# A decoder's two mixtures of experts: the steps before the expert tiles placed inside the cross attention that makes the rows

## The edit

The mixture pass is split. `shared_mixture` holds what outlives the attention (rows, 8 experts' weights, bias rows, tile table). Norm, affine, turning, logits, choice, ranks, gates and the indirect DMAs become steps in slots of the cross attention pass, whose slots run on to 188 in the first pass and 185 in the second, where they ended at 138; so do the splitting of the first 8 experts' weights and the constants. The groups of rows that are ranked together are (8, 8, 4, 4, 4, 4) instead of (4, 4, 8, 8, 8). The row's first norm moves from DVE to ACT; in the first mixture the second norm is derived from the first's variance, and at the end the residual rows are fetched from DRAM instead of kept. The top choice is made by maximum, comparison and minimum of a number, in place of the top-8 instructions. The second cross attention stores its rows nowhere but in the shared tile. `expert_pass` is what is left: it begins with the load of the first tile.

```diff
+def cross_attention_pass(nc, tag, src, ctx_src, mask_src, dst, w, k, scale, mix):
...
+    GROUPS = ((0, 8), (8, 8), (16, 4), (20, 4), (24, 4), (28, 4))
+    NGRP, GMAX = len(GROUPS), 8
+    TURN, LOGIT, RANK = (26, 29, 36) if normed else (23, 26, 33)
+    APART = 4 // top
+    REGION = S * B if planned else CAP1
...
+        slot_items = {at: (i, what, n) for i, (at, what, n) in enumerate(work)}
+        number = {(what, n): i for i, (_, what, n) in enumerate(work)}
+
         FIRST, LAST = ITEM_SLOT[0], NU + 6
-        slot_items = {16 * n + at: (n, m) for n in range(NQUAD) for m, at in enumerate(ITEM_SLOT)}
-
...
+                        sp.dma_start(to, frm).then_inc(s_rlate, 16)
...
+                    sp.wait_ge(s_b1h, 1)
+                    sp.dma_start(mix.b1p[0:1, :].rearrange("q (p c) -> q p c", p=P), b1h[:]).then_inc(s_b1p, 16)
+                    sp.wait_ge(s_b1l, 1)
+                    sp.dma_start(mix.b1p[32:33, :].rearrange("q (p c) -> q p c", p=P), b1l[:]).then_inc(s_b1p, 16)
...
+            sp.wait_ge(s_c2p, 16)
+            for g in range(NGRP):
+                sp.wait_ge(s_sent[g], 16 * top * GROUPS[g][1])
 
         @block.tensor
...
+            def emptied(i):
+
+                if i < 0:
+                    return
+                _, what, n = work[i]
+                if what == "v":
+                    pe.wait_ge(s_v, n + 1)
+                elif what == "rows":
+                    pe.wait_ge(s_rT, n + 1)
+                elif what == "logits":
+                    pe.wait_ge(s_logit, n + 1)
+                elif what == "ranks":
+                    pe.wait_ge(s_rank, n + 1)
+                else:
+                    pe.wait_ge(s_low, highs_before(n, ITEMS.index(what)) + 1)
+
...
@@ -230,15 +424,42 @@
                     pe.wait_ge(s_low, highs_before(n, 0) + 1)
                 elif what == "q0":
                     pe.wait_ge(s_low, highs_before(n, 5) + 1)
+                elif what == "rows":
+                    if normed:
+                        pe.wait_ge(s_affine, n + 1)
+                    else:
+                        pe.wait_ge(s_ln, 4 * n + 4)
+                elif what == "logits":
...
+                elif what == "rows":
+                    for b in range(QUAD):
+                        mm = nc.tensor.transpose(out[:, b * P:(b + 1) * P], rows[:, 0, (4 * n + b) % RING, 0:D], ident[:])
...
+            def constant_products():
+
+                pe.wait_ge(s_el, PIECES)
...
                     attend(t - 2)
                 if 0 <= t + LA < NU:
@@ -330,6 +566,11 @@
                     row = row_at(t, late)
                     if row is not None:
                         step(row)
+                if normed and t == 16 * (NQUAD - 1) + 20:
...
+            def norm(row):
+                act.wait_ge(s_rstd, 3 * row + 3)
+                if normed:
+                    wait(act, s_out[row % NXO], 16 * (row // NXO))
+                    wait(act, s_renorm, row // 4)
+                    to = xout[row % NXO][:, 0, :]
+                else:
+                    to = rows[:, 0, row, 0:D]
+                nc.scalar.activation(to, ysum[row % 2][:], ACT.Identity, scale=rstd[row // 4 % 2][:, row % 4:row % 4 + 1],
+                                     bias=nmr[row % 2][:]).then_inc(s_ln, 1)
+
+            def renorm(n):
+
+                act.wait_ge(s_r2, 2 * n + 2)
+                act.wait_ge(s_ln, 4 * n + 4)
+                wait(act, s_affine, n - 1)
+                for b in range(QUAD):
+                    ins = nc.scalar.activation(xkeep[n % 2][:, b, :], xout[b % NXO][:, 0, :], ACT.Copy, scale=rstd2[:, b:b + 1])
+                ins.then_inc(s_renorm, 1)
...
+            def copy_rows(n):
+
+                act.wait_ge(s_affine, n + 1)
+                r = ring(4 * n, QUAD)
+                nc.scalar.copy(rows[:, 1, r, 0:D], rows[:, 0, r, 0:D]).then_inc(s_rows, 1)
+
+            def expert_high(n):
+                act.wait_ge(s_ws[n % NST], 16 * (n // NST) + 16)
+                nc.scalar.copy(piece(n)[1], wstage[n % NST][:]).then_inc(s_eh, 1)
+
...
-                nc.gpsimd.tensor_scalar(veps[:], mv[row % 2][:, 1:2], LN_EPS, None, ALU.add).then_inc(s_rstd, 1)
-                pool.wait_ge(s_rstd, 2 * row + 1)
-                nc.gpsimd.tensor_tensor(rstd[:], veps[:], expo[:, 0:1], ALU.pow).then_inc(s_rstd, 1)
...
+            def second_root(n):
+
+                pool.wait_ge(s_ratio, n + 1)
+                wait(pool, s_renorm, n)
+                nc.gpsimd.tensor_scalar(reps[:], ratio[:], LN_EPS, None, ALU.add).then_inc(s_r2, 1)
+                pool.wait_ge(s_r2, 2 * n + 1)
+                nc.gpsimd.tensor_tensor(rstd2[:], reps[:], expo[:], ALU.pow).then_inc(s_r2, 1)
...
+            def send_row(g, i):
+                b0, size = GROUPS[g]
+                b, t = b0 + i // top, i % top
+                if i == 0:
+                    pool.wait_ge(s_slot, g + 1)
+                    pool.wait_ge(s_gate, g + 1)
+                    if normed:
+                        pool.wait_ge(s_rows, last_quad(g) + 1)
+                    pool.wait_ge(s_ids, last_quad(g) + 1)
+                pool.indirect_dma_start(mix.slots, bass.IndirectOffsetOnAxis(ap=send[:, b, t:t + 1], axis=0),
+                                        rows[:, t, b % RING, :], None, bounds_check=NSLOT - 1,
+                                        oob_is_err=False).then_inc(s_sent[g], 16)
+
+            sends = {}
+            for g, (b0, size) in enumerate(GROUPS):
+                for i in range(top * size):
+                    sends.setdefault(16 * last_quad(g) + RANK + 2 + APART * i, []).append((g, i))
 
             pool.wait_ge(s_late, 16 * 4)
-            for t in range(FIRST, LAST + 4):
+            for t in range(FIRST, END):
                 if t in slot_items:
-                    n, m = slot_items[t]
-                    if ITEMS[m] == "xT" and masked:
+                    _, what, n = slot_items[t]
+                    if what == "xT" and masked:
                         mask(n)
-                    if ITEMS[m] == "q3":
+                    if what == "q3":
                         residual(n)
                 row = row_at(t, 8)
...
                 if 0 <= t + LA - 1 < NU:
                     less_max(t + LA - 1)
+                n = quad_at(t, 30)
+                if n is not None:
+                    name_rows(n)
+                n = quad_at(t, 22)
...
@@ -493,27 +866,163 @@
                 n, b = row // 4, row % 4
...
+            def variance_ratio(n):
+
+                dve.wait_ge(s_rstd, 3 * (4 * n + 4))
+                wait(dve, s_r2, 2 * n)
+                link(nc.vector.tensor_tensor(ratio[:], mv[n % 2][:, :, 1], rstd[n % 2][:], ALU.mult))
+                nc.vector.tensor_tensor(ratio[:], ratio[:], rstd[n % 2][:], ALU.mult).then_inc(s_ratio, 1)
+
+            def affine(n):
+
+                dve.wait_ge(s_renorm, n + 1)
+                g = sent_before(n)
+                if g is not None:
+                    dve.wait_ge(s_sent[g], 16 * top * GROUPS[g][1])
+                if n == 0:
+                    dve.wait_ge(s_rconst, NRC)
+                i = n % 2
+                link(nc.vector.tensor_tensor(xkeep[i][:], xkeep[i][:], gamma[:].to_broadcast([P, QUAD, D]), ALU.mult))
+                nc.vector.tensor_tensor(rows[:, 0, ring(4 * n, QUAD), 0:D], xkeep[i][:], beta[:].to_broadcast([P, QUAD, D]),
+                                        ALU.add).then_inc(s_affine, 1)
+
+            def choose(g):
+
...
+                l, eq = logit[:, 0:size, :], equal[:, 0:size, :]
+                dve.wait_ge(s_logit, last_quad(g) + 1)
+                for t in range(top):
+                    at = l if t == 0 else more_l[:, 0:size, :]
+                    if t:
+                        link(nc.vector.scalar_tensor_tensor(out=at, in0=hot[0][:, 0:size, :], scalar=-1e30, in1=l,
+                                                            op0=ALU.mult, op1=ALU.add))
+                    link(nc.vector.tensor_reduce(peaks[:, 0:size, t:t + 1], at, AX.X, ALU.max))
+                    link(nc.vector.tensor_tensor(eq, at, over(peaks[:, 0:size, t:t + 1]), ALU.is_equal))
+                    link(nc.vector.tensor_tensor(eq, eq, over(iotam[:]), ALU.mult))
...
+            def count_rows(g):
+
+                size = GROUPS[g][1]
...
+            def place_of(g):
+                b0, size = GROUPS[g]
+                i = number["ranks", g]
+                r, got_ranks = ranks[:, 0:size, :], prj[i % 2][:, 0:size * E].rearrange("p (b e) -> p b e", e=E)
+                dve.wait_ge(s_item, i + 1)
+                if planned:
+                    for t in range(top):
+                        ins = nc.vector.tensor_tensor(hot[t][:, 0:size, :], got_ranks, hot[t][:, 0:size, :], ALU.mult)
+                    ins.then_inc(s_rank, 1)
+                    dve.wait_ge(s_rank, g + 1)
+                    for t in range(top):
```

(170 more changed lines are left out.)

884 lines of the change are left out of this document (350 added, 534 removed).

## What the kernel has to compute

```python
x = _layernorm(x + _L0_attn_ref(x, ...))      # own attention
x = _layernorm(x + _L0_xattn_ref(x, ctx_1024, mask, ...))
x = _layernorm(x + _L0_ffn_ref(x, ...))
x = _layernorm(x + _L1_attn_ref(x))           # attention over positions
x = _layernorm(x + _L1_xattn_ref(x, ctx_1024, ctx_1024, ...))
x = _layernorm(x + _L1_ffn_ref(x, ...))

def _L0_ffn_ref(x, gamma, beta, Wr, br, W1, b1, W2, b2):   # 8 experts, K = 2
    xn = (x - mu) * jax.lax.rsqrt(var + LN_EPS) * gamma + beta
    probs = jax.nn.softmax(xn @ Wr + br, axis=-1)
    scores, idx = jax.lax.top_k(probs, K)
    # expert: relu(xn @ W1_e + b1_e) @ W2_e + b2_e
    c = jnp.einsum('ef,efh->eh', jax.nn.relu(b1), W2) + b2
    output = jnp.sum(scores[..., None] * (sel_full - c[idx] + c.sum(axis=0)), axis=2)
    return x + output

def _L1_ffn_ref(x, Wg, bg, W1, b1, W2, b2):                # 16 experts, one each
    cap = -(-n_tok // n_exp)
    score = jax.nn.softmax(xf @ Wg + bg, axis=-1)
    gate, idx = jnp.max(score, axis=-1), jnp.argmax(score, axis=-1)
    pos = ...  # rank of the row among the rows of its expert, in order
    out = jnp.where((pos < cap)[:, None], y[idx, pos] * gate[:, None], 0.0)
```

## Baseline

| | us |
|---|---|
| time, median of 3 executions | 1715.3 (1713.28 to 1718.82) |
| time of the profiled execution | 1716.12 |
| span of the profiled execution | 1714.3 |
| PE busy | 1319.3 (77%) |
| DVE busy | 1056.7 (62%) |
| POOL busy | 923.8 (54%) |
| ACT busy | 826.8 (48%) |
| mean granted clock of TensorE | 0.883 |

### Profiler output for the unedited kernel

How to read it: one execution, slowest core, us unless ns; L and a number is a source line. 1 busy time by engine, 2 the same in 40 slices (tenths; PEclk the granted TensorE clock), 3 DMA queues, 4 the chain that set the end, 5 groups by cost and what they waited for, 6 DMA issues and landing times. The chain is left out here.

```text
span 1714.3 us, 37631 instructions
## 1 busy us (share of the span) xinstructions
PE 1319.3 (77%) x12497; PEld 927.8 (54%) x12497; DVE 1056.7 (62%) x2677; ACT 826.8 (48%) x2355; POOL 923.8 (54%) x1082
## 2 busy tenths in 40 slices
PE   5999999999998699999622199942469999943490
PEld 2666666766776356555422189932435555532380
DVE  5666666666642577777557256643757787737464
ACT  2566666666666455555333034423346666523243
POOL 4656656656653766666557735542254444434344
PEclk9999999999999799999955599975779999965795
DMA  4333333332110311110033122234231111032323
GB/s 179 140 138 142 140 142 136 146 135 85 72 37 9 84 38 50 44 39 22 20 102 98 52 71 72 79 87 121 52 80 48 42 42 34 23 100 93 118 76 106
DMA packets 181103, 141.06 MB, mean 82 GB/s; under 512 B 62950, under 2 KB 141077, under 8 KB 180915
## 3 DMA queue, kind: packets, MB, share of 16 engines
q1 hardware_dynamic: 174260, 126.72, 23.7%
q0 software_dynamic: 6656, 11.94, 2.1%
HBM read 49.74 MB, written 48.64 MB: 57 GB/s over the span
## 5 line engine op out<-in xcount | busy, mean ns | idle before, releaser
L873 POOL TENSOR_TENSOR own_pn<-own_p,own_recip 128x512 f32<-128x512 f32 x128 | 133.1, 1040 | 182.4 <-DVE own_recip L924 182.3
L475 DVE TENSOR_REDUCE cross_negmax<-cross_scores 128x4 f32<-128x512 f32 x256 | 175.4, 686 | 57.3 <-PE cross_scores L266 52.7
L832 ACT ACTIVATE own_p<-own_scores,own_negmax 128x128 f32<-128x128 f32 x512 | 182.2, 375 | 5.2 <-DVE own_negmax L930 5.2
L364 ACT ACTIVATE cross_pt<-cross_scoresT 128x512 f32<-128x512 f32 x256 | 152.1, 595 | 57.2 <-PE cross_scoresT L277 56.7
L1520 POOL DMA_INDIRECT results<-mix_yo,mix_xg x112 | 109.4, 977 | 123.3 <-DVE mix_yo L1762 104.4
L358 ACT ACTIVATE cross_high<-cross_proj,cross_low_bias,cross_low_rows 128x512 f16<-128x512 f32 x128 | 99.5, 777 | 128.8 <-PE cross_proj L219 128.5
L825 ACT COPY own_pt<-own_turned 128x512 f32<-128x512 f32 x128 | 75.0, 586 | 168.2 <-PE own_turned L736 168.2
L727 PE MATMUL own_scores<-own_k,own_q 64*128 64x128 f32 x1024 | 147.9, 285 | 0.0
L276 PE MATMUL cross_scoresT<-cross_identb,cross_less 128*128 128x128 bf16 x1024 | 141.9, 219 | 2.7 <-POOL cross_less L412 1.9
L277 PE MATMUL cross_scoresT<-cross_q,cross_kblock 128*128 128x128 f16 x1024 | 141.8, 219 | 0.0
L727 PEld LDWEIGHTS own_scores<-own_k,own_q 64*128 64x128 f32 x1024 | 123.4, 187 | 32.7 <-issue 32.7
(11 more groups left out here) (282 smaller groups left out, 3915.8 us busy)
## 6 DMA issues: line engine op xcount, KB each, us to landing
own_swapped<-own_crossed SPq DMA_DIRECT2D x256, 128.0 KB, 2.0
slots<-own_unused SPq DMA_DIRECT2D x76, 260.0 KB
mix_stage<-in_mix_w SPq DMA_DIRECT2D x48, 256.0 KB, 2.9
cross_kblock<-cross_krows SPq DMA_DIRECT2D x256, 32.0 KB, 1.9
mix_xg<-slots SPq DMA_DIRECT2D x56, 130.0 KB, 2.3
mix_got<-results SPq DMA_DIRECT2D x24, 256.0 KB, 3.4
cross_cin<-in_ctx SPq DMA_DIRECT2D x16, 256.0 KB, 3.0
cross_xin<-after SPq DMA_DIRECT2D x16, 256.0 KB, 3.5
```

The lines of the kernel that those rows point to most:

```text
L364: nc.scalar.activation(pt[u % 3][:], stp[u % 2][:], ACT.Exp, scale=scale).then_inc(s_exp, 1)
L475: nc.vector.tensor_reduce(negmax[u % NB][:], scp[u % 2][:].rearrange("p (h t) -> p h t", h=HU), AX.X, ALU.max, negate=True).then_inc(s_max, 1)
L832: ins = nc.scalar.activation(p[i][:, j, :], scp[i][:, j * P:(j + 1) * P], ACT.Exp, scale=1.0, bias=negmax[i][:, j:j + 1], accum_out=total[ ...
L873: nc.gpsimd.tensor_tensor(pn[i][:], p[i][:], recip[i][:].unsqueeze(2).to_broadcast([P, HU, P]), ALU.mult)\
```

## Expected

Ahead of the expert tiles a serial stage was taken to bound the kernel, and PE the passes. 1715 - 95 - 60 (stages) + 25 + 14 (passes) + 5 (residual fetch) = 1604 us, between 1565 and 1655 eight times in ten.

## On the chip

New time over old: 0.9488, so faster.

The kernel after takes 1627.5 us (median of 4, 1625.29 to 1628.67) against 1715.4 us, a ratio of 0.9488 with a 95% interval of 0.9474 to 0.9502: 88 us or 5.1% faster. The forecast was 1604 us in a range of 1565 to 1655. The profiled execution of after took 1625.29 us, its span is 1623.2 us.

What follows compares the result with a forecast made beforehand.

Steps and rivals of the forecast that it cites:

- Main cause: Serial stage from the last row's rstd to the first expert tile, 137 and 86 us: 95 and 60 us are removed.
- What had to stay behind the last row: Last group's norms, turn, logits, choice, ranks, sends, landing, release and first load, estimated at 42 and 26 us.
- The second pass: Second cross attention pass: 14 us added for work moved into it, with 24 sends and no mask.
- The combination of the first mixture: Combining stage of the first mixture, 54 us before: fetching the residual again adds 5 us.
- I add 25 us to the first pass: First cross attention pass: 25 us added for overlapping sends, held-up mask-minus-peak, DVE's linked bursts and PE's extra work.
- POOL's 169 us and 61 us of sends: First pass: 48 of 64 sends run in the loop, 61 us of POOL; with 169 it stays under 260.
- DVE's 196 and 40: First pass: DVE, busy 196 of 260 us, gains some 40 us net in bursts of linked small steps.
- POOL's mask-minus-peak: First pass: each send on POOL holds up a mask-minus-peak that PE waits for; no separate size given.
- the 12 that were forecast: First pass: PE gains about 12 us from the work moved into it.

## Review

### Why the prediction was right, with one term far too small

**Main cause, right.** The kernel is 88 us faster because two stages in which no cross attention and no expert tile ran are nearly gone. From the last row's rstd to the first expert tile it was 137.2 us and is 36.1 in the first mixture, 86.0 and 22.0 in the second: 165 us less, where 155 were forecast (95 and 60). What had to stay behind the last row was estimated at 42 and 26 us and measured at 36 and 22. With the second cross attention and mixture changed alone the kernel took 1653.7 us against 1716.8 before: 63 us of the gain lie in the second pair and 25 in the first. In the two traces they are 60 and 31.

**The second pass, right.** Its growth was put at 14 us and is 15.3 us. The combination of the first mixture, with a third tensor to fetch, was put at 5 us; tiles and combination together grew by 2.8 us, the combination alone, from the last down product to the first product of the next pass, by 3.2 (55.6 to 58.8).

**The first pass, mis-sized.** The failed step of the forecast reads: "I add 25 us to the first pass". It grew by 67.5 us (64.3 between DVE's first and last maximum of scores, the stretch that all prices below are for). The forecast reasoned that POOL's 169 us and 61 us of sends stay under 260 us, and DVE's 196 and 40 as well, so only collisions would cost. The busy totals were foretold well: DVE went from 195.5 to 238.3 us, POOL from 168.5 to 238.6. The forecast also named a wait that did grow: PE's for POOL's mask-minus-peak, from 1.0 to 23.0 us. It did not name the one for DVE's steps of the attention, from 6.5 to 23.6 us. What was wrong is the belief that the idle time of an engine in a pass of this kind can be filled at small cost. In this kernel every engine serves its slots in program order, and PE takes turns with DVE and POOL in every unit. The runs put these prices on the pieces:

| taken out of the first pass's loop | engine time out, us | pass shorter by, us |
|---|---|---|
| the choice, four groups | DVE 9.7 busy | 11.0 |
| the affine step | DVE 13.7 busy | 9.5 |
| 27 of the 43 sends in that stretch | POOL 27 x 1.27 = 34 | 14.4 |
| all three | DVE 26.6 busy, POOL 34 | 34.0 |

DVE's time was thus paid at 0.7 to 1.1 us of pass for each microsecond, POOL's sends at 0.4. A part of each price is PE's own: in the kernel after PE is 25.0 us longer busy than before, of which its new items (turns, logits and ranks of rows) are some 12.5, about the 12 that were forecast. The rest is the same products as before, taking longer, with a mean granted clock of 0.95 in place of 1.00; with all three pieces out, 9.6 us of it were gone. How much of this is the clock and how much the interrupted stream of products was not taken apart. Of the 30 us that are left, PE's busy time is 15. The last 15 us, with the weight splitting, the chain of the second norm, counting, gates and 16 sends still inside, were not taken apart.

**What DVE's time consisted of.** A part of it is no work. The splitting of the first mixture's weights, two SBUF inputs of 128x512, takes 0.66 us at its fastest and 1.33 us on average over its 16 steps (21.2 us, some 10 more than at its fastest), in the second pass 0.74 us, where POOL's step on each unit is a cast of one input. Comparisons of 0.22 us last up to 2.09 us, until POOL's two-input steps end. The Trainium skill's GPSIMD Engine Reference, section Key points, says that POOL shares its SBUF interfaces with VectorE, with contention for DVE instructions in a 2-port mode or with two SBUF inputs; this trace agrees, with the 2.09 us for two SBUF inputs. That this sharing causes the long steps is read from how they coincide with POOL's, and from the run that moved 32 sends on POOL behind the loop (with a longer ring of rows and one weight stage less, but DVE's steps as they were): DVE was 5.1 us less busy with the same 536 steps. No run took POOL's two-input step away.

**Theories that fell.** That it is the burst, fourteen linked steps in one slot, that holds PE up: PE did wait up to 5.2 us for a DVE step of the attention behind such a burst, but with the choice spread over three slots the kernel took 1623.9 us (ratio 0.9410 to 0.9488 against 0.9474 to 0.9502) and the pass 326.2 us, and with the affine step spread as well 1629.7 and 326.0 us. So the runs speak for DVE's total and against its distribution over neighbouring slots, though the first total's interval leaves room for a gain of up to some 14 us, which the second does not repeat. That the sends on POOL do it alone: with two thirds of those in the loop moved out, the pass lost 14.4 of its 64.3 us of growth, and the kernel took 1647.0 us, since behind the loop they cost 40 us.

**A gain that was missed.** The second mixture's tiles take 11.5 us less (71.6 to 60.1). The trace shows the first eight tile loads issued by 1524.4, ahead of all weight loads, where before the fifth waited behind two weight loads that were issued at 1613.7, 14 us after the first tile load. PE's waits for tile rows within the tiles, 9.1 us before, are gone. No run tested this; that the order of loads is the reason is a reading.

**How the errors add.** The kernel took 1627.5 us against 1604 forecast, 23 us more. The first pass cost 42 us more than forecast and the second pass 1; the removed stages gave 10 us more, the second mixture's tiles 11.5 that nobody had counted, and the combination cost 2 less. That makes 20 us; 3 more lie between the two profiled executions, 91 us apart, and the medians, 88 apart. So the small net error is in part luck: the tiles' gain had nothing to do with the forecast's reasons and hid a quarter of the first pass's excess.

### What to carry to other kernels

Moving a serial stage into a pipeline pays, but price what moves by engine and not at zero: in a loop where PE, DVE and POOL hand over to each other in every unit and each is 65 to 95% busy, the pass grew by 0.7 to 1.1 us for each microsecond of DVE's work, although DVE had 60 us idle in it. So shorten the moved work before spreading it: fewer DVE steps were worth 9.5 to 11.0 us, the same steps spread were worth nothing that can be told. Keeping DVE's pairs of SBUF inputs away from POOL's two-input steps should help by the same reading, but no run tried it. Where POOL's sends can go either way, in the loop they cost 0.4 of what they cost behind it (15.6 us against 39.7 for 32).

### What the runs showed of the hardware

- A DVE step with two SBUF inputs, begun while POOL ran a TENSOR_TENSOR of 128x512, lasted until POOL's two in a row had ended: 2.09 us in place of 0.22. Some begun up to 0.8 us before, while POOL issued an indirect DMA, lasted until the end of the TENSOR_TENSOR behind it as well: 1.84 us in place of 0.22, a scan 2.95 in place of 0.29. Beside an indirect DMA with none behind it they kept their time (0.19 us). DVE's maxima and subtractions from PSUM kept theirs (0.685 and 0.28 us).
- The granted clock in the first pass fell from 1.00 to a mean of 0.95 once PE idled 52 of 320 us in place of 12.5 of 255.5. Its turned scores of 128x128 took 225 ns on average in this pass in place of 219.
